# A gated cross-attention and feed-forward block: attention rebuilt on 64-row tiles, one per head

## The diff under test

Each head now has its own 64 contraction rows of the array: 48 rows of products, a mask row and a row for the maximum. Two heads of a pair lie in rows 0 to 49 and 64 to 113 of the stacks. A score step takes the first 128 keys of one head; the last 26 keys of eight heads (four even or four odd ones per tile) share two tiles, so a half chunk of eight heads has 10 steps and a chunk 20. The maxima are made in units of two pairs, four matmuls of 154 columns into two PSUM banks, which one reduction of 616 elements per partition reads; there is one such tile, and the next unit waits for the reduction. The values are multiplied in three groups per half chunk: heads 0 to 3, heads 4 to 7, and the last keys of all eight in 32-row and 32-column tiles. A maximum copy and its DMAs now come per half chunk. The copy of the values of the current batch (v_cur), its DMAs and the clearing of the padded stack rows are gone. The split of the normalised x into float16 parts moves to GpSimd ahead of the transposes, which become float16 ones. The rest of a chunk's attention (normalisation, output projection) is done in the following chunk's steps, and the hardware loop over batches is unrolled.

```diff
+FULL = P
+REST = KEYS - FULL
+QUAD = 32
+KEYS_PAD = FULL + QUAD
+STEPS = HALF_HEADS + 2
+HALVES = CHUNKS * DT
+GROUPS = 2
...
+HEAD_ROWS = 64
+MASK_ROW = 3 * DH
+MAX_ROW = MASK_ROW + 1
+STACK_ROWS = MAX_ROW + 1
...
+UNIT_PAIRS = 2
+UNITS = TILES * HALF_PAIRS // UNIT_PAIRS
...
+            def stack_q(n, t):
+                if n >= 2:
+                    sp.wait_ge(st_psum, STEPS * (DT * (n - 2) + t + 1))
+                sp.wait_ge(q_bounced[t], 48 * (n + 1))
+                for r in range(2):
+                    row = HEAD_ROWS * r
+                    of_pairs = q_scratch[n % 2, t].rearrange("(a r) i d n -> r i d a n", r=2)[r]
+                    sp.dma_start(q_stack[row:row + MASK_ROW, n % 2, HALF_PAIRS * t:HALF_PAIRS * (t + 1), :],
+                                 of_pairs).then_inc(q_stacked[t], 16)
+            def stack_max(n, t):
+                sp.wait_ge(mxt_sb, DT * n + t + 1)
+                for r in range(2):
+                    row = HEAD_ROWS * r + MAX_ROW
+                    sp.dma_start(q_stack[row:row + 1, n % 2, HALF_PAIRS * t:HALF_PAIRS * (t + 1), :],
+                                 neg_max_t[HALF_PAIRS * r:HALF_PAIRS * (r + 1), t, :]).then_inc(max_stacked[t], 16)
...
-            def next_v(c, b, g):
-                sp.wait_ge(pv_psum, GROUPS * c + (g + 1 + CREDIT["pv_psum"]))
-                sp.dma_start(v_cur[0:ROWS, 2 * g:2 * g + 2, :, :, :],
-                             v_all[0:ROWS, b + 1, 2 * g:2 * g + 2, :, :, :]).then_inc(v_ready[g], 16)
...
-            sp.wait_ge(v_step, 4)
-            sp.wait_ge(v_fixed, 4)
-            sp.wait_ge(zeroed, 2)
-            for g in range(GROUPS):
-                sp.dma_start(v_cur[0:ROWS, 2 * g:2 * g + 2, :, :, :],
-                             v_all[0:ROWS, 0, 2 * g:2 * g + 2, :, :, :]).then_inc(v_ready[g], 16)
...
-            pool.memset(v_cur[96:P, :, :, :, :], 0.0).then_inc(zeroed, 1)
-            pool.memset(probs[96:P, :, :].rearrange("p s n -> p (s n)"), 0.0).then_inc(zeroed, 1)
-            pool.wait_ge(zeroed, 3)
...
+            def split_x(n):
+                pool.wait_ge(normed, n + 1)
                 pool.wait_ge(xt_psum, DT * n)
-                rows_n = x_sb[:, bass.ds(TILES * (0 if isinstance(n, int) and n == CHUNKS else n), TILES), :]
-                pool.tensor_tensor(xh[:], rows_n,
-                                   mean_var[:, :, 0:1].broadcast_to([P, TILES, DIM]), ALU.subtract).then_inc(centred, 1)
-                pool.wait_ge(centred, n)
-                pool.tensor_tensor(xh[:], xh[:], rstd[:].unsqueeze(2).broadcast_to([P, TILES, DIM]),
-                                   ALU.mult).then_inc(normed, 1)
+                pool.tensor_copy(x16[:, 0], xh[:]).then_inc(x_high, 1)
+                pool.wait_ge(x_high, n + 1)
+                pool.tensor_tensor(x16[:, 1], xh[:], x16[:, 0], ALU.subtract).then_inc(x_split, 1)
...
+            def exp_step(c, t, k):
+                half = DT * c + t
+                act.wait_ge(st_psum, STEPS * half + k + 1)
+                if k == 0 and half >= 2:
+                    act.wait_ge(pv_psum, half - 1)
+                act.activation(probs[:, half % 2, k, :], st_bank[k % 2][:, :], ACT.Exp,
                                scale=EXP_SCALE).then_inc(exp_done, 1)
...
+            def max_unit(n, t, v):
+                tile, w = divmod(v, HALF_PAIRS // UNIT_PAIRS)
+                if v == 0 and n:
+                    dve.wait_ge(mxt_psum, DT * (n - 1) + t + 1)
+                dve.wait_ge(mx_psum, UNITS * (DT * n + t) + v + 1)
+                dve.tensor_reduce(neg_max[:, tile, t, :, UNIT_PAIRS * w:UNIT_PAIRS * (w + 1)],
+                                  mx[:, :, 0:UNIT_PAIRS * KEYS].rearrange("q r (a k) -> q r a k", a=UNIT_PAIRS),
+                                  AX.X, ALU.max, negate=True).then_inc(mx_reduced, 1)
...
-            def max_tile(n, m):
-                t, p = max_place(m)
-                if m == 0 and not first(n):
-                    dve.wait_ge(mxt_psum, n)
-                dve.wait_ge(mx_psum, MX * n + m + 1)
-                dve.tensor_reduce(neg_max[:, t, 2 * p:2 * p + 2],
-                                  mx_bank[m % 3][:, 0:PAIR_KEYS].rearrange("q (r k) -> q r k", r=2),
-                                  AX.X, ALU.max, negate=True).then_inc(mx_reduced, 1)
...
+            def max_unit(n, t, v, first_r):
+                b, parity = n // PER_BATCH, n % 2
+                tile, w = divmod(v, HALF_PAIRS // UNIT_PAIRS)
+                if v == 0:
+                    pe.wait_ge(q_stacked[t], 16 * Q_STACK_DMAS * (n + 1))
+                    pe.wait_ge(mxt_sb, DT * n + t)
+                pe.wait_ge(mx_reduced, UNITS * (DT * n + t) + v)
+                for r in (first_r, 1 - first_r):
+                    rows = slice(HEAD_ROWS * r, HEAD_ROWS * r + MAX_ROW)
+                    for a in range(UNIT_PAIRS):
+                        p = HALF_PAIRS * t + UNIT_PAIRS * w + a
+                        last = pe.matmul(mx[:, r, KEYS * a:KEYS * a + KEYS],
+                                         q_stack[rows, parity, p, P * tile:P * tile + P],
+                                         k_stack[rows, p, b, 0:KEYS], start=True, stop=True)
+                last.then_inc(mx_psum, 1)
...
+            def scores(c, t, k):
+                half, b, parity = DT * c + t, c // PER_BATCH, c % 2
+                if k == 0:
+                    pe.wait_ge(max_stacked[t], 32 * (c + 1))
+                if STEPS * half + k >= 2:
+                    pe.wait_ge(exp_done, STEPS * half + k - 1)
+                r = k % 2
+                rows = slice(HEAD_ROWS * r, HEAD_ROWS * r + STACK_ROWS)
+                if k < HALF_HEADS:
+                    p = HALF_PAIRS * t + k // 2
+                    last = pe.matmul(st_bank[r][:, :], k_stack[rows, p, b, 0:FULL], q_stack[rows, parity, p, :],
+                                     start=True, stop=True)
+                else:
+                    for q in range(HALF_PAIRS):
+                        p = HALF_PAIRS * t + q
+                        last = pe.matmul(st_bank[r][QUAD * q:QUAD * q + QUAD, :], k_stack[rows, p, b, FULL:KEYS_PAD],
+                                         q_stack[rows, parity, p, :], start=True, stop=True)
+                last.then_inc(st_psum, 1)
+            def values(half, g):
+                c, t = divmod(half, DT)
+                pe.wait_ge(exp_done, STEPS * half + 4 * g + 4)
+                if half:
+                    pe.wait_ge(pv_sb, GROUPS * (half - 1) + g + 1)
+                for x in range(4):
+                    pe.matmul(pv_bank[g][QUAD * x:QUAD * x + QUAD, :], v_full[:, c // PER_BATCH, HALF_HEADS * t + 4 * g + x, :],
+                              probs[:, half % 2, 4 * g + x, :], start=True, stop=False)
+            def rest_values(half):
+                c, t = divmod(half, DT)
+                pe.wait_ge(exp_done, STEPS * half + STEPS)
+                for r in range(2):
+                    for q in range(HALF_PAIRS):
+                        rows = slice(QUAD * q, QUAD * q + REST)
+                        at = QUAD * (2 * (q % 2) + r)
+                        last = pe.matmul(pv_bank[q // 2][at:at + QUAD, :], v_rest[rows, c // PER_BATCH, t, r, :],
+                                         probs[rows, half % 2, HALF_HEADS + r, :], start=False, stop=True)
+                last.then_inc(pv_psum, 1)
...
+            for c in range(CHUNKS):
+                half = DT * c
+                for s in range(DT * STEPS):
+                    t, k = divmod(s, STEPS)
+                    scores(c, t, k)
+                    if k < UNITS and c + 1 < CHUNKS:
+                        max_unit(c + 1, t, k, 1 - k % 2)
+                    if s == 0 and c:
+                        values(half - 1, 1)
+                    if s == 1 and c:
+                        rest_values(half - 1)
+                    if s == 2 and c + 2 < CHUNKS:
+                        if c:
+                            pe.wait_ge(att_done, GROUPS * (half - 2) + 2)
+                        else:
+                            pe.wait_ge(q_lo_done, DT + 1)
+                        x_transposes(c + 2, 0)
+                    if s == 3 and c + 2 < CHUNKS:
+                        if c:
+                            pe.wait_ge(at_sb, half - 1)
+                        else:
+                            pe.wait_ge(q_lo_done, DT + 2)
+                        x_transposes(c + 2, 1)
+                    if s == 4 and c:
+                        pe.wait_ge(xt_done, DT * min(c + 2, CHUNKS - 1) + 1)
+                        norm_transposes(half - 1, 0, work[0])
+                    if s == 5:
+                        if c:
+                            pe.wait_ge(xt_done, DT * min(c + 2, CHUNKS - 1) + 2)
+                            pe.wait_ge(at_sb, half - 1)
+                            norm_transposes(half - 1, 1, work[1])
+                        else:
+                            pe.wait_ge(bo_ready, 1)
+                        values(half, 0)
```

(162 more changed lines are left out.)

888 lines of the change are left out of this document (346 added, 542 removed).

## What the kernel has to compute

```python
x = x + tanh(g_xattn) * attention(layernorm(x), ctx)   # x: 4 x 1024 x 256, ctx: 4 x 154 x 256
x = x + tanh(g_ffn)   * ffn(layernorm(x))              # int weights / 127, hidden size 768
# attention: 16 heads of 16; q = ln(x) Wq + bq; k, v = ctx Wk + bk, ctx Wv + bv
sim  = (q @ k.T) / sqrt(16);  sim = where(mask, -max_float, sim)
out  = softmax(sim) @ v;      return out @ Wo + bo
# ffn: h = silu(x Wg.T) * (x Wu.T);  return h @ Wd.T
```

## The kernel as it stood

| | |
|---|---|
| three timed executions | 453.68, 455.69, 456.33 us |
| span of the profiled execution | 453.5 us |
| PE (TensorE matmul) busy | 400.8 us, 88% |
| DVE (VectorE) busy | 298.8 us, 66% |
| ACT (ScalarE) busy | 231.8 us, 51% |
| POOL (GpSimd) busy | 96.2 us, 21% |

### Profiler output for the unedited kernel

How to read it: one execution, slowest core, us unless ns; L and a number is a source line. 1 busy time by engine, 2 the same in 40 slices (tenths; PEclk the granted TensorE clock), 3 DMA queues, 4 the chain that set the end, 5 groups by cost and what they waited for, 6 DMA issues and landing times. The chain is left out here.

```text
span 453.5 us, 8142 instructions
## 1 busy us (share of the span) xinstructions
PE 400.8 (88%) x2374; PEld 213.4 (47%) x2374; DVE 298.8 (66%) x706; ACT 231.8 (51%) x421; POOL 96.2 (21%) x96
## 2 busy tenths in 40 slices
PE   1798508999989999989999989998999999999993
PEld 1455302354543553443544534435566566566553
DVE  5678502877856858747768567615969779778661
ACT  2183205666554566546655655765734444443440
POOL 8429380332060060150230400001011011001000
PEclk9998956999998999999999999999999999999999
DMA  7386039412031030030120210000001101101111
GB/s 202 75 193 154 23 96 328 149 58 68 22 100 31 0 117 13 22 119 0 36 85 20 78 53 3 0 1 0 3 1 46 46 0 46 46 0 46 48 46 49
DMA packets 31239, 27.48 MB, mean 61 GB/s; under 512 B 5936, under 2 KB 30688, under 8 KB 31216
## 3 DMA queue, kind: packets, MB, share of 16 engines
q1 hardware_dynamic: 31072, 27.08, 20.0%
q0 software_dynamic: 144, 0.12, 0.2%
HBM read 16.32 MB, written 9.02 MB: 56 GB/s over the span
## 5 line engine op out<-in xcount | busy, mean ns | idle before, releaser
L606 ACT ACTIVATE probs<-st_bank 103x512 f32<-103x512 f32 (+1 forms) x192 | 105.4, 595 | 64.9 <-PE st_bank L925 64.1
L785 DVE TENSOR_REDUCE neg_max<-mx_bank 128x2 f32<-128x308 f32 x256 | 105.0, 470 | 48.5 <-PE mx_bank L910 48.2
L925 PE MATMUL st_bank<-q_stack,k_stack 128*103 128x512 f16 (+1 forms) x192 | 71.6, 401 | 17.1 <-DMA q_stack<-neg_max_t 14.9
L910 PE MATMUL mx_bank<-k_stack,q_stack 126*128 (+1 forms) x256 | 69.5, 306 | 8.6 <-DMA q_stack<-q_scratch 6.5
L939 PE MATMUL pv_bank<-probs,v_cur 128*32 128x512 f32 x512 | 69.7, 617 | 0.3 <-ACT probs L606 0.3
L132 POOL TENSOR_TENSOR var_eps<-mean_var,eps 128x4 f32<-128x4 f32 x16 | 3.2, 201 | 285.6 <-DVE mean_var L151 285.6
L1435 ACT ACTIVATE n_silu<-n_gate_bank 128x512 f32<-128x512 f32 x48 | 28.6, 597 | 58.5 <-PE n_gate_bank L1526 58.4
L910 PEld LDWEIGHTS mx_bank<-k_stack,q_stack 126*128 126x128 f16 x256 | 21.7, 99 | 66.1 <-DVE neg_max L785 40.9
L1486 DVE SCALAR_TENSOR_TENSOR n_hidden<-n_up_bank,n_silu 128x512 f32<-128x512 f32 x48 | 32.8, 684 | 26.4 <-PE n_up_bank L1526 26.2
L925 PEld LDWEIGHTS st_bank<-q_stack,k_stack 128*103 (+3 forms) x192 | 24.0, 129 | 43.0 <-DMA q_stack<-neg_max_t 15.3
L1540 PE MATMUL n_down_bank<-w_d,n_h_hi 128*128 128x256 f16 x192 | 42.9, 273 | 0.9 <-DVE n_h_lo L1466 0.9
(11 more groups left out here) (123 smaller groups left out, 543.4 us busy)
## 6 DMA issues: line engine op xcount, KB each, us to landing
q_stack<-q_scratch SPq DMA_DIRECT2D x48, 128.0 KB, 2.6
out_dram<-x_sb SPq DMA_DIRECT2D x7, 512.0 KB, 2.9
x_sb<-in_x_dram SPq DMA_DIRECT2D x1, 2560.0 KB, 10.2
q_scratch<-q_hi SPq DMA_DIRECT2D x16, 128.0 KB, 3.8
q_scratch<-q_lo SPq DMA_DIRECT2D x16, 128.0 KB, 2.5
v_cur<-v_all SPq DMA_DIRECT2D x16, 103.0 KB
x_sb<-in_x_dram SPq DMA_DIRECT2D x3, 512.0 KB, 5.7
ctx<-in_ctx_t_dram SPq DMA_DIRECT2D x4, 308.0 KB, 5.1
```

Of the source, the lines that this page charges most:

```text
L606: act.activation(probs[0:n, i % (2 * ST_PER_GROUP), :], st_bank[i % 2][0:n, :], ACT.Exp, scale=EXP_SCALE).then_inc(exp_done, 1)
L785: dve.tensor_reduce(neg_max[:, t, 2 * p:2 * p + 2], mx_bank[m % 3][:, 0:PAIR_KEYS].rearrange("q (r k) -> q r k", r=2), AX.X, ALU.max, nega ...
L910: pe.matmul(mx_bank[m % 3][:, 0:PAIR_KEYS], q_stack[0:MAX_ROW, parity, p, P * t:P * t + P], k_stack[0:MAX_ROW, p // HALF_PAIRS, b, p % HAL ...
L925: pe.matmul(st_bank[i % 2][0:m, :], k_stack[:, p // HALF_PAIRS, b, p % HALF_PAIRS, ROWS * tile:ROWS * tile + m], q_stack[:, parity, p, :], ...
```

## Expected

The prediction took TensorE to bound steady attention, nine tenths busy there. From 456 us it subtracted 12 us before the first chunk and 14 us over eight chunks, giving 430 us, range 412 to 446 us.

## Measured

Change in run time: +5.7%.

The changed kernel takes 482.21 us (median of four executions, 477.49 to 490.0) against 455.25 us for the kernel before: a ratio of 1.0568, with a 95% interval of 1.0509 to 1.0626. It is slower by about 27 us. Some executions of a kernel run at a lower clock than its others, here the longest of the four; every ratio in this document leaves them out, while the medians hold all executions.

A forecast was written before the change was run, and what follows sets the result against it.

The forecast's parts named there:

- 12 us gained before the first chunk: Before the first chunk: TensorE's 14.9 us wait for the first maxima shrinks as v_cur DMAs and clearing go; 12 us net.
- 14 us gained over eight chunks: In attention chunks: fewer score and maximum steps, mostly offset by serial maximum rounds; 1.8 us less per chunk, 14 us over eight.
- the overlap: At the start: v_cur DMAs holding the queue 11.9 us go, so most of TensorE's 14.9 us wait was counted as gained.
- I had taken 3 us: First maxima: slower because each unit waits for the reduction before it, leaving 12 us net from a 14.9 us wait.
- 4 to 5 us less work for TensorE: Per chunk: 24 score and 32 maximum matmuls become 20 steps and 16 units in overlapping row halves, saving 4 to 5 us.
- the value groups: Value matmuls in each chunk: stay near their present 8.7 us.
- The maximum rounds: In each chunk: with one maximum tile every unit is a serial round, giving back much of the saving.
- The estimate of 0.75 us: VectorE's maximum reduction: 616 elements take 0.75 us, estimated from 471 ns for 308.
- the round of 1.2 us: Each maximum unit: matmuls, a 616-element reduction and two semaphores in series take about 1.2 us, limiting steps with little other work.
- exponentials alone: ScalarE in attention: its four fewer exponentials are off the path, so no gain was counted.
- a chunk at 30.5 us: Kernel before, steady attention: 105 reductions in 100 us at 32 maximum matmuls a chunk give about 30.5 us per chunk.
- The other side: Attention chunks: row halves do not overlap, serial maxima stretch a chunk to 33 us, ending at 464 us; chance of slower 0.09.

## Afterwards

### Why the prediction was wrong

The forecast was 430 us, made of 12 us gained before the first chunk and 14 us gained over eight chunks. The measured time is 482.2 us, a loss of 27 us. The main cause is that TensorE, whose program is a fixed order, now waits for long rounds of other engines. Two of them matter most: the one maximum tile with its long reduction, and GpSimd's order before the first chunk. With GpSimd's order mended alone the kernel took 471.0 us, 11 us less. With that and a reduction of 152 elements in place of 616 it took 452.9 us, another 18 us less. That run leaves out three quarters of each reduction, so the 18 us are a bound on what the long round costs and not what a full reduction could win back; some 4 of them are the clock of one chunk.

- **The start: 12 us were to be gained.** The first scores did start earlier, but by 5.0 us (63.5 against 68.5 us), and from there the first chunk took 20.3 us more (44.4 against 24.2 us). Start and first chunk together are 15.3 us longer, not 12 us shorter. The step that failed is the overlap: I had read which transfers go, not what stands in the time that they had filled. First, the first maxima end 8.6 us later (57.4 against 48.9 us). TensorE waits 10.1 us for their reductions, where it waited 1.8 us before: 0.9 us before nine of the 16 units and 0.9 to 1.1 us before the transposes that end each half. I had taken 3 us. Second, in the first chunk TensorE waits 10.1 us for GpSimd, which prepares the third chunk's rows only after the output bias has come and been added twice, and 6.6 us more for reductions. GpSimd had this order before, too, hidden in TensorE's wait of 14.9 us for the first maxima.

- **The clock there was no term of the sum.** From 60 to 110 us the granted clock was 0.57 and 0.72 of full speed (averages between its two levels, 1.2 and 2.4 GHz), where the kernel before had 0.67 and 1.00 in stretches of the same length. With GpSimd's order mended it was 0.64 and 0.86, but over the whole first chunk 0.66 against 0.63, and TensorE was busy 31.9 against 32.2 us. So the 10.5 us that the mended order gave back by the start of the feed-forward part are about the wait of 10.1 us itself. What the low clock costs there beside the kernel before is open.

- **The chunks: 1.8 us each were to be gained; the five full ones cost 1.9 us each.** The forecast was 4 to 5 us less work for TensorE from scores and maxima, with most of it given back. Measured by chunk, TensorE's busy time fell by 2.1 us (30.0 to 27.9 us), and its idle time grew by 4.0 us (1.1 to 5.1 us). Both terms were mis-sized. Most of the work saved is not in scores and maxima but in the value groups, which were to stay as they were: eight groups of 1.0 us a chunk became six (over the run 69.7 us of busy time became 37.6 and 18.0 us). Scores and maxima of the two row halves do overlap, a score and a maximum starting together, but they gain little: from there to the next matmul on the full array are 0.45 us, against about 0.49 us for a score (0.22) and two maxima (0.13 or 0.14 each) one after another before the change. The half that has the score also has two of the four maximum matmuls, about 0.35 us by these rates (an estimate), which leaves 0.10 us. The Trainium skill says in TensorEngine Tiling (Array Packing), section Tiling Modes, that a change of the tiling mode drains TensorE. The gap agrees with that, though no run here isolates it.

- **The maximum rounds were named but under-sized.** The estimate of 0.75 us for the longer reduction was near (0.80 us measured), and so was the round of 1.2 us. The failure is where it was taken to bind. The 5.1 us of waits in a full chunk are 1.8 us for the reductions, 1.0 us behind the transposes of the maxima (twice 0.50 us, for which the profile names no engine; by the code the next unit waits for VectorE's copy of the transposed maxima), 2.0 us for ScalarE and 0.3 us for VectorE's q_lo. Shortening the reduction saved 5.0 us in the first maxima, 3.4 us in the first chunk, 1.1 us in a full chunk at full clock, and 6.7 us in the seventh chunk. There two waits for reductions (0.9 and 0.7 us) had stood right before a fall of the clock to half speed for 10.3 us; with the short ones (0.4 and 0.2 us) the clock stayed full, though it then fell for a while in two other chunks. That these waits cause the fall is likely and not shown. The shorter reduction also takes 62 us of work from VectorE, but VectorE stood idle 92 us before these reductions, so its load is not the likelier reading.

- **ScalarE was looked at for its exponentials alone.** It is busy 44%, but the order of its copies holds TensorE in the first half of each full chunk: 1.2 us for the copy of att_t and 0.8 us for the two copies of the transposed x, which take 1.04 us for 1024 float16 elements where a copy of 512 float32 elements took 0.59 us. This half stayed at 17.8 us when the reductions were shortened at full clock. The copy of att_t taken one exponential earlier brought 0.5 us a chunk.

- **The base held an obstacle that the change removed.** The forecast put a chunk at 30.5 us. The kernel before took 29.7 us in three of these six chunks and 31.6 to 34.0 us in the others, where TensorE waited 1.7 to 2.1 us for the transfer of the queries. The changed kernel shows no such wait in its full chunks, and still takes 33.0 us.

- **The other side was seen, with the wrong condition.** I gave it 464 us and made it hang on row halves that don't overlap. They do overlap, and the chunk still takes 33.0 us, the number named there.

- **What the depth is worth stays open.** When the kernel before had to reduce all maxima before each second maximum matmul, it took 521.2 us. That limits it to two tiles and also makes it drain both, and the two were not tried apart. Two reductions of 308 elements, one per bank, in place of one of 616 changed little (484.4 us alone, and 469.1 against 471.0 us with GpSimd's order mended), because the unit's last matmuls still wait for both. What a third tile would bring the changed kernel is open.

### What to carry to other kernels

Before merging producer and consumer steps into larger ones over fewer buffers, count how far the producer may run ahead: making each pair of maxima wait until all before it were reduced cost the kernel before 14%, and splitting the long reduction without another tile gave back under 2 us. When a wait at the start is removed, follow each engine's fixed order to the next thing that it meets; here that was 10.1 us of GpSimd behind an addition that nobody needed yet, and the removed wait had hidden it. An engine at 44% busy can still set the pace where its copies stand between two steps of the busiest engine.

### What the runs showed of the hardware

Matmuls on rows 0 to 49 and 64 to 113 started together (151.46 us both), and two scores with four maximum matmuls on alternating halves started within 0.23 us, yet the next full-array matmul came 0.45 us behind a score and its unit (151.46 to 151.91 us, and again 261.61 to 262.06 us). A reduction on VectorE took 314, 471 and 797 ns for 152, 308 and 616 elements per partition, so doubling it from 308 to 616 saved only 15% of the time per element. GpSimd took 4.83 us to normalise 1024 elements per partition in four instructions with two operands per partition, against 3.8 us in the two longer ones before. From 85 to 110 us the granted clock averaged 0.72, behind a wait that had ended at 78.5 us, although TensorE was busy 21.3 of those 25 us. In the seventh chunk it stood at half speed for 10.3 us, behind 7.0 us in which TensorE was busy 4.9 us; with the short reductions it stayed full there, and the chunk took 25.5 us in place of 32.2.
